# A four-layer transformer on eight cores: the zero products in TensorE's gaps left out

## The diff under test

The counts of zero products are set to 0 everywhere. `keep_clock` is still called and does nothing with a count of 0; nothing else is moved.

```diff
-IDLE = {("self", True): (1, 3), ("self", False): (4, 0), ("cross", True): (0, 0), ("cross", False): (5, 0),
-        ("ff", True): (8, 0), ("ff", False): (8, 0)}
-IDLE_FIRST = 8
+IDLE = {(kind, big): (0, 0) for kind in ("self", "cross", "ff") for big in (True, False)}
+IDLE_FIRST = 0
```

## What the kernel has to compute

```
# x: 8 x 256 x 256, cond: 8 x 256, ctx: 8 x 77 x 192, all float32; 16 heads
for layer in range(4):                    # head size 64 in layers 0 and 1, 16 in layers 2 and 3
    h = layernorm(x) * (1 + scale1(cond)) + shift1(cond)
    x = x + softmax(q(h) k(h)^T / sqrt(dh)) v(h) @ Wo + bo          # self-attention, 256 keys
    h = layernorm(x) * (1 + scale2(cond)) + shift2(cond)
    x = x + softmax(q(h) k(ctx)^T / sqrt(dh)) v(ctx) @ Wo2 + bo2    # cross-attention, 77 keys
    h = layernorm(x) * (1 + scale3(cond)) + shift3(cond)
    x = x + act(h @ W1 + b1) @ W2 + b2                              # feed-forward, 1024 wide
return x
# layer 0: rotary positions on q and k, a normalised ctx, no scale and shift of its own for feed-forward;
# layer 1: gated feed-forward
```

## Baseline

| | |
|---|---|
| median of 3 runs | 493.58 us (488.48 to 498.84) |
| the profiled execution's own time | 483.21 us |
| its span on the slowest core | 481.4 us (cores 475.4 to 481.4) |
| busy: TensorE matmul | 371.8 us (77%) |
| busy: TensorE weight load | 287.1 us (60%) |
| busy: VectorE | 332.4 us (69%) |
| busy: ScalarE | 282.9 us (59%) |
| busy: GpSimd | 183.1 us (38%) |
| granted TensorE clock, mean of the core | 0.908 |
| chain that ended last | TensorE 40%, VectorE 32%, ScalarE 19%, issue 4% |

### One profiled run, no edit

The page is one execution under the profiler, slowest core; times in us unless marked ns, Lnnn a source line. Parts: engine busy times, 40 slices in busy tenths (PEclk is TensorE's granted clock), DMA queues, the critical chain, the costliest instruction groups (busy, mean ns, idle before and its releaser), DMA issues.

```text
span 481.4 us, 10070 instructions; the slowest of 8 cores (475.4 to 481.4 us)
## 1 busy us (share of the span) xinstructions
PE 371.8 (77%) x3868; PEld 287.1 (60%) x3868; DVE 332.4 (69%) x760; ACT 282.9 (59%) x658; POOL 183.1 (38%) x118
## 2 busy tenths in 40 slices
PE   2688799768696599997859797676769777777866
PEld 1445466645585467775749686565456566664645
DVE  3757977857875457777687467899586359985843
ACT  1536678524827389993464547755282847863834
POOL 1737667312904539781530232560130330701010
PEclk9879989989889899999778899799785999897999
DMA  7944455310330507760210305400120213000000
GB/s 164 270 150 131 133 143 164 100 56 1 95 125 7 180 13 219 223 204 15 57 45 1 121 1 168 152 1 1 25 75 1 99 13 132 1 3 0 3 1 23
DMA packets 13479, 39.90 MB, mean 83 GB/s; under 512 B 1483, under 2 KB 4472, under 8 KB 13432
## 3 DMA queue, kind: packets, MB, share of 16 engines
q1 hardware_dynamic: 13432, 39.25, 27.4%
HBM read 38.99 MB, written 0.26 MB: 82 GB/s over the span
## 4 chain that ended last, share of the span: by engine, by line
PE 40%; DVE 32%; ACT 19%; issue 4%; DMA 2%; POOL 2%; SPq 0%; DVEq 0%; ACTq 0%; POOLq 0%
PE bank L564 11%; PE bank L566 10%; PE bank L565 10%; ACT probs L1024 6%; DVE turned L1100 5%; DVE neg_max L1261 5%; PE bank L816 3%; DVE keys L1148 3%; PE bank L731 2%; ACT turned L1032 2%; DVE mod_raw L1303 2%; DMA vec<-in_vectors 2%; ACT tall L1013 2%; ACT ff_w L928 2%; ACT bank L1013 2%
## 5 line engine op out<-in xcount | busy, mean ns | idle before, releaser
L1024 ACT ACTIVATE probs<-bank,neg_max 128x256 f32<-128x256 f32 (+1 forms) x256 | 85.2, 418 | 48.0 <-DVE neg_max L1261 47.3
L1261 DVE TENSOR_REDUCE neg_max<-bank 128x2 f32<-128x512 f32 (+1 forms) x96 | 58.8, 614 | 25.1 <-PE bank L566 24.1
L1100 DVE TENSOR_TENSOR turned<-bank,turned 128x512 f16<-128x512 f32 (+1 forms) x96 | 64.9, 676 | 14.6 <-ACT turned L1032 13.9
L816 PE MATMUL bank<-ident,probs 128*128 128x128 f32 (+1 forms) x384 | 65.0, 299 | 5.4 <-DVE turned L1100 3.4
L1494 POOL TENSOR_TENSOR rstd<-var_eps,minus_half 128x2 f32<-128x2 f32 (+1 forms) x15 | 9.7, 646 | 147.2 <-DVE var_eps L1117 147.2
L1032 ACT CAST turned<-bank 128x512 f16<-128x512 f32 (+1 forms) x96 | 57.1, 607 | 8.1 <-PE bank L816 8.1
L1472 POOL TENSOR_TENSOR self_w<-staging,self_w 128x1024 f16<-128x1024 f32 x18 | 39.0, 2167 | 47.5 <-ACT self_w L928 47.0
L816 PEld LDWEIGHTS bank<-ident,probs 128*128 128x128 f32 (+1 forms) x384 | 47.8, 158 | 13.3 <-issue 10.5
L1472 POOL TENSOR_TENSOR cross_w<-staging,cross_w 128x1024 f16<-128x1024 f32 (+1 forms) x21 | 43.8, 2085 | 29.3 <-ACT cross_w L928 28.6
L1472 POOL TENSOR_TENSOR ff_w<-staging,ff_w 128x1024 f16<-128x1024 f32 x18 | 38.4, 2132 | 32.4 <-ACT ff_w L928 31.9
L938 ACT ACTIVATE hidden<-bank,shift,gain 128x128 f32<-128x128 f32 x24 | 10.9, 455 | 66.0 <-PE bank L666 65.8
(11 more groups left out here) (196 smaller groups left out, 1248.0 us busy)
## 6 DMA issues: line engine op xcount, KB each, us to landing
staging<-in_w SPq DMA_DIRECT2D x58, 512.0 KB, 4.6
staging<-in_mod_w SPq DMA_DIRECT2D x11, 512.0 KB, 4.3
rows<-in_out_b SPq DMA_DIRECT2D x12, 128.0 KB, 4.5
x<-in_x SPq DMA_DIRECT2D x1, 256.0 KB, 2.9
staging<-in_w SPq DMA_DIRECT2D x1, 256.0 KB, 5.9
out_dram<-x SPq DMA_DIRECT2D x2, 128.0 KB, 1.7
cond<-in_cond SPq DMA_DIRECT2D x1, 128.0 KB, 3.9
cos_t<-in_cos_t SPq DMA_DIRECT2D x1, 128.0 KB, 7.7
```

Source lines behind the costliest of these rows:

```text
L816: last = nc.tensor.transpose(g[0:n, i * N + qt * P:i * N + (qt + 1) * P], probs[:, ring, at:at + n], ident[:])
L1024: last = nc.scalar.activation(probs[:, ring, r * w:(r + 1) * w], bank(st, ("scores", u))[:, r * w:(r + 1) * w], ACT.Exp, bias=neg_max[:, m ...
L1100: return nc.vector.tensor_tensor(o, src, high, ALU.subtract)
L1261: nc.vector.tensor_reduce(neg_max[:, (st.unit0 + u) % 4, 0:rows_n], s, AXX, ALU.max, negate=True)\
```

## On the chip

Run time went up by 2.3%.

Without the zero products the kernel takes 499.01 us (median; before, on the same chips, 491.55 us). The ratio is 1.0228, with a 95% interval of 1.018 to 1.0277: slower, by about 11 us, which may or may not be over 2%. The ratio is larger than that of the two medians (1.015) because it is taken from the faster executions of each kernel alone: in the others one die or both were granted a lower clock, whatever the kernel.

The account below looks back on a forecast made before the run. The prediction took TensorE's low clock at stage openings to set the loss: eight openings at 0.9 us, 7.2 us, less some 0.7 us saved, plus 6.5 us, giving 500 us, 8 times in 10 between 491 and 510.

Parts of the forecast that it names:

- The zero products' own time is nearly free: In gaps between stages: 62 zero products, some 23.6 us of TensorE time, nearly none on the path; some 0.7 us saved.
- The zero products keep the clock up, and the opening pays without them: At openings behind gaps: without zeros the clock starts low, a product costs 104 ns instead of 56 ns, for about 28.
- 0.9 us for each opening: Per losing opening: 28 x 48 ns = 1.3 us, put at 0.9 us as VectorE or ScalarE ends some waits.
- Eight openings can lose: Of twelve openings, the first, two without zeros and one feed-forward cannot lose; the other eight lose 7.2 us in all.
- The first opening starts slow already: Kernel's first opening: granted clock 0.50 for 28 products (2.90 us) after idle 13.00 to 17.30; not counted as able to lose.
- The other side, a clock that holds through short gaps: In gaps of 3 to 4 us: the clock holds without zeros, only the products' own time and contention go, giving 491 us.

## Review

### Why the prediction was right in direction and short in size

The main cause of the slowdown: without the zero products TensorE's clock is low when six of the stages begin, and their first products run at 1.2 instead of 2.4 GHz while every other engine waits for them. The six are feed-forward of layers 0, 2 and 3, cross-attention of layers 2 and 3 and self-attention of layer 3; they lose 1.1 to 2.5 us each, 10.6 of the 11.1 us by which the mean core became longer. In the plainest of them, feed-forward of layer 2, 48 products took 5.09 us at a granted clock of 0.50 where they had taken 2.69 us at 1.00. The same 62 products made 8 columns wide left the kernel slow (ratio 1.0252), and 38 full ones ahead of the six openings gave the whole time back (0.999).

That the median of 499.01 us lies within 1 us of the 500 that was forecast is luck in part. The forecast put 6.5 us on a median of three runs, 493.58 us, which 21 runs put at 491.55, and the loss was about 11 us and not 6.5. The greater chance (0.70) stood on a change within 2%; the measured one is 2.28%, and its interval leaves that open.

The Trainium skill, "TensorE: Matmul & The Clock Gate", section "HAM oscillation — how this bites in real kernels", describes a kernel whose gaps are waits for DMA: the clock falls in the wait and every burst behind one starts slow. The trace agrees in part: ahead of feed-forward of layer 0 the clock was 1.00 for the first 5.00 us of a gap without zeros, fell before its end, and the opening ran at 0.65; ahead of feed-forward of layer 2 it was 0.50 already before the gap.

- **"The zero products' own time is nearly free"**: right. Ahead of cross-attention of layer 2 the gap from the last product to the turn was 2.52 us with five of them and 2.51 us without. The chain of waits had shown them for 2.13 us only because TensorE was the engine that ended last by a hair; VectorE's tile was ready at the same moment. The forecast gain was 0.7 us. Where the clock was the same without zeros, the stretch from the old stage's last product to the 49th of the next became 0.31 us shorter ahead of self-attention of layer 1 and no shorter ahead of self-attention of layer 2 and feed-forward of layer 1.
- **"The zero products keep the clock up, and the opening pays without them"**: the opening pays, and on the path; a product costs 106 ns instead of 56 ns, near the 104 ns read from the first opening. "Keep up" is only part of what they did. Ahead of feed-forward of layer 2 and cross-attention of layers 2 and 3 the clock was at 0.50 before the gap began, in both kernels, and the zeros brought it back in time for the opening. It fell in the gap itself, once they were gone, ahead of feed-forward of layer 0 and self-attention of layer 3.
- **"0.9 us for each opening"**: the step that failed. It took 28 slow products, 1.3 us, and struck off a third for stretches where another engine ends the wait. The six openings lost 1.8 us in the mean (10.6 / 6). All 48 products of the plainest one ran slowly, not 28. The four transposes ahead of them were slower too, 1.12 us where they had taken 0.76 us. And little came back later: of 2.1 us lost by feed-forward of layer 0 some 0.7 us, of 2.5 us by that of layer 2 some 0.4 us, of 1.7 us by that of layer 3 some 0.2 us.
- **"Eight openings can lose"**: six did. Ahead of self-attention of layers 1 and 2 the opening kept its clock without zeros in eleven of twelve readings (two stages on six cores). There VectorE's row statistics of the first half run while TensorE still makes the second half of the output, so that TensorE's longest wait was 2.79 and 2.65 us where feed-forward of layer 2 had 3.37 and then 1.14 us. That this is why the clock held is not shown: self-attention of layer 3, built in the same way and with a wait of 2.65 us, lost 1.6 us. Fewer openings at a higher price gave 10.6 us where 8 x 0.9 = 7.2 us had been forecast.
- **"The first opening starts slow already"**: true of the core that was read. On two of the eight cores of before the 48 products took 2.7 us; after, none of the eight took below 3.9 us. Whether this reaches the end is open.
- **The other side, a clock that holds through short gaps**: it did so in two places, self-attention of layers 1 and 2, and cost nothing there, but for one of the six cores, which lost 0.9 us ahead of the first of them. Feed-forward of layer 1 cost nothing either, but because its clock falls without its eight zeros as it did with them. In the other six it was low at the opening, on nearly every core.

The clock as a whole is no measure of the loss. On cores that show two levels only, a mean clock of 0.907 over 478.3 us is 2 x 0.093 x 478.3 = 89 us at the low level, and 0.871 over 489.4 us is 126 us: 37 us more of low clock cost 11 us. The Trainium skill, "TensorE: Matmul & The Clock Gate", section "HAM oscillation — how this bites in real kernels", reckons half of the slow time as lost; an estimate by it would be 18 us, where 11 us were measured. The 37 us cost no more than 11 because, in the mean of the cores, some 13 of the 37 us lie in the gaps, where TensorE has little to do, and some 25 us in the openings up to the 49th product; half of these 25 is 12.5 us, near the loss. The first stage is left out of both, as the kernel without zeros has no record of the clock there.

### What to carry to other kernels

Full-width products of zeros in a gap can be worth more than they cost: look at the granted clock in the stretch behind the gap, and at whether the first products there are on the chain, before taking them out as waste. Price a low-clock opening by all the products up to where another engine takes over the chain, and take nothing off for slack that no row shows. Not every gap needs them: here 38 of 62 gave the whole time back, to within 0.24%, and which ones is read from the clock and length of each opening without them. Look at the clock ahead of the gap as well: in three of the six gaps the products had to bring it back and not to hold it.

### What the runs showed that was not expected

- A stage can pay for zeros taken away elsewhere: with none ahead of the feed-forwards, self-attention of layer 3 lost 1.6 us on all eight cores behind its own four zero products. Its gap had a granted clock of 1.00 and its opening one of 0.63. Why the clock fell there was not tried.
- The clock's column is no evidence before its first record: in the kernel without zeros it reads 1.00 for 16.90 to 19.80 us, where the products come 102 ns apart. The distance between products of one shape is the better clock.
- A zero product of 8 columns takes 168 ns by its record, one of 512 columns 380 ns; sixty-two of the narrow ones were as good as none.
- Eight full-width products in the gap are no guarantee either: behind them the 48 products of feed-forward of layer 1 took 3.9 to 5.1 us on all eight cores of before, and those of feed-forward of layer 3 took 4.1 us on two of the eight, against 2.69 us at the high level.
